# Experts on routed rows, gathered by indirect DMAs, in place of all experts over all tokens

**Profiler page.** The page is one execution under the profiler, slowest core; times in us unless marked ns, Lnnn a source line. Parts: engine busy times, 40 slices in busy tenths (PEclk is TensorE's granted clock), DMA queues, the critical chain, the costliest instruction groups (busy, mean ns, idle before and its releaser), DMA issues. The chain is left out here.

```text
span 1308.1 us, 24673 instructions
## 1 busy us (share of the span) xinstructions
PE 1220.0 (93%) x7168; PEld 1055.2 (81%) x7168; DVE 954.8 (73%) x2018; ACT 701.2 (54%) x1860; POOL 642.5 (49%) x664
## 2 busy tenths in 40 slices
PE   6888879999999999999999999999995999999995
PEld 5767767888888878888878888888884788888885
DVE  3857647767777767677767677677773699999997
ACT  3003236666656756666656666666661555555552
POOL 0600045555666655565746665565542344555452
PEclk9868979999999999999999999999996899999998
DMA  9300011020010121111121020011012011111100
GB/s 280 101 1 1 1 49 23 20 65 26 18 55 20 26 60 26 25 50 25 21 65 25 18 58 18 25 25 25 17 26 81 27 49 48 48 48 48 38 10 33
DMA packets 37039, 53.23 MB, mean 41 GB/s; under 512 B 12368, under 2 KB 21392, under 8 KB 35888
## 3 DMA queue, kind: packets, MB, share of 16 engines
q1 hardware_dynamic: 36912, 51.75, 14.5%
HBM read 50.55 MB, written 1.18 MB: 40 GB/s over the span
## 5 line engine op out<-in xcount | busy, mean ns | idle before, releaser
L936 ACT ACTIVATE a_probs<-ps,a_nbias 128x128 f32<-128x128 f32 (+7 forms) x256 | 192.7, 753 | 156.2 <-DVE a_nbias L1052 155.5
L1064 DVE TENSOR_TENSOR a_pT_l<-ps,a_pT_h 128x512 fp32r<-128x512 f32 x288 | 185.0, 684 | 92.4 <-ACT a_pT_h L946 92.3
L1052 DVE CUSTOM_DVE_ANT_0 ps<-ps,a_mask,a_nqrs 128x128 f32<-128x128 f32 (+7 forms) x256 | 206.6, 821 | 62.6 <-issue 38.4
L805 POOL TENSOR_TENSOR a_qsum<-a_qrot 128x512 f32<-128x512 f32 x64 | 82.3, 1285 | 233.0 <-DVE a_qrot L699 233.0
L946 ACT ACTIVATE a_pT_h<-ps 128x512 fp32r<-128x512 f32 x288 | 159.7, 619 | 11.2 <-PE ps L1214 10.4
L1214 PE MATMUL ps<-ident,a_probs 128*128 128x128 f32 x1152 | 154.9, 274 | 4.8 <-DVE a_pT_l L1064 3.8
L1392 POOL TENSOR_TENSOR m_act_l<-m_act_f,m_act_h 128x512 fp32r<-128x512 f32 x64 | 82.7, 1293 | 150.1 <-ACT m_act_h L1450 150.1
L50 PE MATMUL ps<-a_kT_h,a_qT_h 128*128 128x512 f32 (+3 forms) x384 | 133.5, 348 | 13.0 <-DVE a_qT_l L1039 3.9
L1214 PEld LDWEIGHTS ps<-ident,a_probs 128*128 128x128 f32 x1152 | 130.3, 140 | 18.0 <-DVE a_pT_l L1064 8.0
L51 PE MATMUL ps<-a_kT_l,a_qT_h 128*128 128x512 f32 (+3 forms) x384 | 134.3, 350 | 0.0
L52 PE MATMUL ps<-a_kT_h,a_qT_l 128*128 128x512 f32 (+3 forms) x384 | 133.9, 349 | 0.0
(11 more groups left out here) (206 smaller groups left out, 3231.7 us busy)
## 6 DMA issues: line engine op xcount, KB each, us to landing
a_recip<-recip_rows SPq DMA_DIRECT2D x64, 256.0 KB, 3.6
m_raw<-in_m_w SPq DMA_DIRECT2D x32, 385.0 KB, 3.0
a_wset<-in_a_wset SPq DMA_DIRECT2D x8, 1024.0 KB, 6.0
r_xT<-in_xT SPq DMA_DIRECT2D x1, 1024.0 KB, 5.7
x_tok<-in_x SPq DMA_DIRECT2D x1, 1024.0 KB, 9.4
f_quant<-in_f_up_q SPq DMA_DIRECT2D x1, 1024.0 KB, 11.8
f_scale<-in_f_up_scale SPq DMA_DIRECT2D x2, 512.0 KB, 11.7
f_quant<-in_f_down_q SPq DMA_DIRECT2D x1, 1024.0 KB, 14.3
```

Source lines behind the costliest of these rows:

```text
L936: act.activation(probs[:, s % 2, h, 0:L], score_bank(s, h), ACT.Exp, scale=-1.0, bias=nbias[:, s % 2, h:h + 1], accum_out=total[:, s % 2, ...
L1052: dve.tensor_tensor_reduce(out=score_bank(s, hh), in0=score_bank(s, hh), in1=mask[:, S - L:S], scale=nqrs[:, s % 2, hh:hh + 1], scalar=-MA ...
L1064: dve.tensor_tensor(pT_l[:, u % FBUF, :], turn_bank(("p", s, kt)), pT_h[:, u % FBUF, :].bitcast(F32), ALU.subtract).then_inc(pT_lo, 1)
```

**Starting point.**

| what | value |
|---|---|
| median time | 1308.95 us |
| the profiled execution's own time | 1309.91 us |
| span of its trace | 1308.1 us |
| first DMA of the expert stage issued at | 1001.37 us |
| TensorE busy, whole span | 93% |
| VectorE / ScalarE / GpSimd busy, whole span | 73% / 54% / 49% |
| TensorE busy from 1000 to 1280 us | 273.67 of 280 us, granted clock 0.96 |
| DMA, whole span | 53.23 MB, mean 41 GB/s |

**Reference program.**

```python
logits = x @ gate_w.T + gate_b                      # 1024 x 32
topk_logits, topk_idx = jax.lax.top_k(logits, 4)
topk_weight = jax.nn.softmax(topk_logits, axis=-1)
# for each token and each of its 4 experts (x repeated, sorted by expert):
gate = jax.lax.ragged_dot(xt, w_gate, group_sizes) + b_gate[gid]    # 256 -> 128
up = jax.lax.ragged_dot(xt, w_up, group_sizes) + b_up[gid]          # 256 -> 128
gate = jnp.minimum(gate, 7.0)
up = jnp.clip(up, -7.0, 7.0)
activated = (up + 1.0) * gate * jax.nn.sigmoid(1.702 * gate)
outs = jax.lax.ragged_dot(activated, w_down, group_sizes) + b_down[gid]   # 128 -> 256
y = jnp.sum(outs * topk_weight[..., None], axis=1)
x = _layernorm(x + y)
```

**Patch.** Each token's row (256 values, 32 coefficients and its number) is scattered by indirect DMAs to a region of DRAM rows per expert. The regions and four arrays of sums are first filled from a constant, by DMAs that ScalarE issues at the head of the attention stage. 63 tiles of 128 rows, one for each expert and 31 for what runs over, are loaded and go through plain fp32 matmuls; their weighted results are added to four DRAM arrays by indirect adding DMAs, which are then loaded and summed. The attention stage's closing norm moves into the expert stage and is no longer split; semaphores of earlier stages are cleared for later use. The core of the diff:

```diff
+REGION = S
+DUMMY = NE * REGION
+OVER = NE - 1
+TILES = NE + OVER
+XW = D + NE + 1
+WW = 3 * D + 2 + NE
+YBUF = 4
...
 def attention_stage(...)
         @block.scalar
         def _(act):
+            scratch.prepare(act, d)
...
+class ExpertRows:
+    def __init__(self, nc, ctx):
+        self.x = nc.dram_tensor("expert_rows", (DUMMY + P, XW), F32).ap()
+        self.y = [nc.dram_tensor(f"expert_sums{b}", (S + P, D), F32).ap() for b in range(YBUF)]
+        self.filled = ctx.enter_context(nc.semaphore("e_filled"))
+
+    def prepare(self, act, d):
+        rows = self.x.rearrange("(n p) c -> p n c", p=P)
+        act.dma_start(rows, d["c_empty_row"].rearrange("p (o c) -> p o c", o=1).broadcast_to([P, DUMMY // P + 1, XW]))\
+           .then_inc(self.filled, 16)
+        for y in self.y:
+            zero = d["c_empty_row"][:, 0:D].rearrange("p (o c) -> p o c", o=1).broadcast_to([P, NT, D])
+            act.dma_start(y[0:S, :].rearrange("(t p) c -> p t c", p=P), zero).then_inc(self.filled, 16)
...
 def moe_stage(...)
+        NX, NW = 10, 12
+        LAST4 = TILES - 12
+        def ybuf(i):
+            return i % YBUF if i < LAST4 else 2 + i % 2
...
         @block.sync
+            for i in range(NW):
+                load_weights(i)
+            sp.wait_ge(spread, 16 * NT * TOPK)
+            for i in range(NX):
+                load_rows(i)
+            sp.wait_ge(where_done, 2)
+            for i in range(NX, TILES):
+                load_rows(i)
+                if i - NX + NW < TILES:
+                    load_weights(i - NX + NW)
+            for b in range(2):
+                sp.wait_ge(added[b], 16 * count[b])
+                sp.dma_start(ysum[:, b, :, :], scratch.y[b][0:S, :].rearrange("(t p) n -> p t n", p=P))\
+                  .then_inc(early_loaded[b], 16)
...
         @block.gpsimd
+            norm_in.pool(pool)
...
+            pool.wait_ge(scratch.filled, 16 * (1 + YBUF))
+            pool.wait_ge(slot_done, 1)
+            for t in range(NT):
+                pool.wait_ge(coef_done, t + 1)
+                for k in range(TOPK):
+                    pool.indirect_dma_start(scratch.x, bass.IndirectOffsetOnAxis(slot[:, t, k:k + 1], 0), xa[:, t, :], None)\
+                        .then_inc(spread, 16)
+            for i in range(TILES):
+                b = ybuf(i)
+                pool.wait_ge(y_done, i + 1)
+                if turn[i] >= 1:
+                    pool.wait_ge(added[b], 16 * turn[i])
+                pool.indirect_dma_start(scratch.y[b], bass.IndirectOffsetOnAxis(
+                    xs[:, i % NX, D + NE:XW].bitcast(mybir.dt.uint32), 0), yb[:, b, :], None, compute_op=ALU.add)\
+                    .then_inc(added[b], 16)
...
         @block.scalar
+            def weighted(i):
+                b = ybuf(i)
+                act.wait_ge(down_mm, i + 1)
+                act.wait_ge(weight_done, i + 1)
+                if turn[i] >= 1:
+                    act.wait_ge(added[b], 16 * turn[i])
+                act.activation(yb[:, b, :], y_bank(i), ACT.Copy, scale=weight[:, i % 4:i % 4 + 1]).then_inc(y_done, 1)
+            rows_transposed(0)
+            for i in range(TILES + 2):
+                if i + 1 < TILES:
+                    rows_transposed(i + 1)
+                if i < TILES:
+                    gelu(i)
+                if i >= 2:
+                    weighted(i - 2)
...
         @block.tensor
+            def transpose_rows(i):
+                pe.wait_ge(xs_loaded[i % NX], 16 * (i // NX) + 16)
...
+                for k in range(KD):
+                    last = pe.transpose(xs_bank(i)[:, k * P:(k + 1) * P], xs[:, i % NX, k * P:(k + 1) * P], ident)
+                last.then_inc(xs_tr, 1)
+            def gate_up(i):
...
                 for a in range(2):
                     for k in range(KD):
-                        w = slice(a * D + k * NI, a * D + (k + 1) * NI)
-                        last = split_matmul(pe, ps[:, 2 * (m % 2) + a, :], w_h[:, j, w], w_l[:, j, w],
-                                            xT_h[:, k, cols], xT_l[:, k, cols], k == 0, k == KD - 1)
+                        last = pe.matmul(gu_bank(i)[:, a * P:(a + 1) * P],
+                                         w[:, i % NW, a * D + k * NI:a * D + (k + 1) * NI], xsT[:, i % 2, k, :],
+                                         start=(k == 0), stop=(k == KD - 1))
                 last.then_inc(gu_mm, 1)
+            def down(i):
+                pe.wait_ge(act_done, i + 1)
+                if i >= 2:
+                    pe.wait_ge(y_done, i - 1)
+                pe.matmul(y_bank(i), act_f[:, i % 4, :], w[:, i % NW, 2 * D:3 * D], start=True, stop=True)\
+                  .then_inc(down_mm, 1)
```

More of the change, by code:

```diff
@@ L273, in retention_stage @@
         norm = Norm(nc, ctx, "rn", x_tok, xT_h, xT_l, ident, (ps[:, 6, :], ps[:, 7, :]))
+        spent += [norm.s_stats, norm.s_mv, norm.s_rstd, norm.s_x, norm.s_tr, norm.s_hi, norm.s_lo]
         N_LOADS = 8
@@ L748, in slot @@
                     spread_recip(g, s - 1)
+            for semaphore in spent:
+                sp.sem_clear(semaphore)
             sp.dma_start(mask[:], d["c_mask"]).then_inc(mask_loaded, 16)
@@ L1339, in moe_stage @@
-        x_joined, logit_mm, logit_done, absent_set, best_done, slots_set = (sem(n) for n in (
-            "x_joined", "logit_mm", "logit_done", "absent_set", "best_done", "slots_set"))
+        key, kept = sb("key", [P, NT, NE]), sb("kept", [P, NT, 8])
+        slot = sb("slot", [P, NT, TOPK], mybir.dt.uint32)
+        steps, over, cum, below = sb("steps", [P, NE, 7]), sb("over", [P, NE]), sb("cum", [P, NE]), sb("below", [P, NE])
+        junk = sb("junk", [P, NE])
+        owner, passed, row0, row1 = sb("owner", [P, 1]), sb("passed", [P, 1]), sb("row0", [P, 1]), sb("row1", [P, 1])
@@ L1349, in moe_stage @@
-        norm = Norm(nc, ctx, "mn", x_tok, None, None, ident, (None, None))
-        TPH = HALF // P
-        PER = EPB * NHALF
-        LATER = 2
+        spread = sem("spread")
+        xs_loaded, w_loaded = [sem(f"xs_loaded{j}") for j in range(NX)], [sem(f"w_loaded{j}") for j in range(NW)]
+        xs_tr, xsT_done, gu_mm, gate_done, up_done, up1_done, glu_done, weight_done, act_done = (sem(n) for n in (
+            "xs_tr", "xsT_done", "gu_mm", "gate_done", "up_done", "up1_done", "glu_done", "weight_done", "act_done"))
@@ new lines, in moe_stage @@
+        down_mm, y_done = sem("down_mm"), sem("y_done")
+        added = [sem(f"added{b}") for b in range(YBUF)]
+        early_loaded = [sem(f"early_loaded{b}") for b in range(2)]
+        late_loaded = [sem(f"late_loaded{q}") for q in range(NT // 2)]
+        sum_done, stored = sem("sum_done"), sem("stored")
+        norm = Norm(nc, ctx, "mn", x_tok, None, None, ident, (None, None))
+        LAST4 = TILES - 12
+        def ybuf(i):
+            return i % YBUF if i < LAST4 else 2 + i % 2
+        turn, count = [], [0] * YBUF
@@ L1356, in moe_stage, with x_bank, xs_bank, gu_bank @@
+        for i in range(TILES):
+            turn.append(count[ybuf(i)])
+            count[ybuf(i)] += 1
+        def x_bank(t):
+            return ps[:, t % 4, 0:D]
+        def xs_bank(i):
+            return ps[:, i % 2, 0:D]
+        def gu_bank(i):
+            return ps[:, 2 + i % 2, 0:D]
+        def y_bank(i):
+            return ps[:, 4 + i % 2, 0:D]
         block = ctx.enter_context(nc.Block())
@@ L1361, in _, with load_weights @@
             sp.dma_start(gate_b[:], d["m_gate_b"].broadcast_to([P, NE])).then_inc(gate_loaded, 16)
-            for e in range(EPB):
-                sp.dma_start(raw[:, e, :], d["m_w"][e]).then_inc(w_loaded[e], 16)
+            sp.dma_start(before[:], d["c_before"].rearrange("p (a n) -> p a n", a=2)).then_inc(route_loaded, 16)
+            sp.dma_start(table[:], d["c_route"]).then_inc(route_loaded, 16)
             sp.dma_start(b_down[:], d["m_b_down"]).then_inc(down_loaded, 16)
[L1365 to L1368, removed]
+            def load_weights(i):
+                if i >= NW:
+                    sp.wait_ge(down_mm, i - NW + 1)
+                if i < NE:
+                    sp.dma_start(w[:, i % NW, :], d["m_w"][i]).then_inc(w_loaded[i % NW], 16)
+                else:
+                    e = sp.value_load(where[i - NE:i - NE + 1, 1:2], min_val=0, max_val=NE - 1)
+                    sp.dma_start(w[:, i % NW, :], d["m_w"][bass.ds(e, 1)].rearrange("o p c -> (o p) c"))\
+                      .then_inc(w_loaded[i % NW], 16)
@@ new lines, in load_rows @@
+            def load_rows(i):
+                if i >= NX:
+                    j = i - NX
+                    sp.wait_ge(added[ybuf(j)], 16 * turn[j] + 16)
+                if i < NE:
+                    rows = scratch.x[i * REGION:i * REGION + P, :]
+                else:
+                    r = sp.value_load(where[i - NE:i - NE + 1, 0:1], min_val=0, max_val=DUMMY)
+                    rows = scratch.x[bass.ds(r, P), :]
+                sp.dma_start(xs[:, i % NX, :], rows).then_inc(xs_loaded[i % NX], 16)
```

(212 more changed lines are left out.)

193 lines of the change are left out of this document (86 added, 107 removed).

**After the run.** The kernel now needs 9.7% more time.

The kernel became slower: 1437.07 us median of 4 runs (1432.86 to 1438.8) against 1308.72 us for the kernel before, a ratio of 1.0971 (95% interval 1.0939 to 1.1003).

The account below looks back on a forecast made before the run. Matmuls were taken to pace the old expert stage (about 307 us), and the fill's hold on ScalarE to delay attention: 1309 + 135 (fill) - 15 (expert stage) gives about 1430 us, range 1320 to 1510 us.

Parts of the forecast that it names:

- The fill: Head of attention on ScalarE: 42.2 MB at 280 GB/s takes 151 us, nearly all with ScalarE held; +135 us on the path.
- The expert part: Last stage: 63 tiles at 2.9 us, 183 us, plus head, scatters and closing work; about 290 us, 15 us less than before.
- The head: Routing work opening the expert stage: some 40 us until the coefficients stand, ahead of the scatters.
- The 32 scatters: On GpSimd after the routing head: no row gave a price; 1.5 us allowed each, 48 us.
- after the last add: End of the expert stage: the sums' last adds, reload, norm and store, put at 20 us.
- strongest counter-case: Fill handed over without holding ScalarE, draining beside attention, tiles at 2.3 us: 1309 - 55, about 1255 us; faster given 0.15.

**Why the prediction was right, and where it was wrong.**

**The outcome.** The forecast was 1430 us, and 1437.07 us was measured; the kernel is 9.7% slower. The direction and its cause were foreseen; the nearness of the number is luck. The main cause is that ScalarE, which opens attention, first issues 42.2 MB of DMAs that fill DRAM, one large transfer and four of 1 MB, and stands for 198 us in the issues behind the large one. Attention's first row starts at 362.9 in place of 166.3 us, and its closing norm starts 197.7 us later; the expert part behind it gives only 68.9 us back. With the same five transfers in another order, the large one last, the hold was 14.8 us and the kernel took 1294.36 us, 143 us less than the kernel after and 1.2% less than the kernel before (95% interval 0.9 to 1.5%).

**The fill.** The prediction put the fill at 151 us, from the 280 GB/s of the opening loads, and +135 us on the path. The mechanism was right: a filled queue holds the engine that has more to issue, and attention can't start without ScalarE. With 28.0 of the 42.2 MB, the large transfer cut into six pieces, the hold was 125.9 us, which is nearly in proportion. The step that failed is the rate: the fill moved 197 to 221 GB/s where the loads into SBUF had moved 280, its large transfer needed 193.8 us to land, and the term was +197.7 us, not +135. Why a fill is slower than a load no run shows. The wording was too coarse as well: the large transfer held nobody by itself (0.73 us to issue); what stood was the next issue.

**The expert part.** The prediction took 2.9 us for a tile, adding the durations of TensorE's records one after the other (4.8 us at the durations of earlier records, perhaps half of that at full clock), 183 us for 63 tiles, and 15 us of gain in all. The part from attention's closing norm to the end went from 315.1 to 246.2 us, 69 us less. The step that failed is the sum of durations: records of a matmul overlap. The gate and up products of a tile are eight records of 282 ns in the mean, but take 0.91 us, and a tile took 1.7 us of TensorE's time at full clock (36.34 us busy in 47 us for 253 records, twelve a tile, at a granted clock of 1.00). The tiles took 2.5 us each (156.7 us for 63), and TensorE was not what they waited for: after the first tile it stood 26 us itself, waiting for loaded rows (59.5 us in all, 33.1 of them ahead of the first). So the tiles were 26 us below the forecast. The head was sized too long too: 19.8 us to the first scatter for a forecast of 40. The 32 scatters took 39.5 us until the last one's transfer began, for a forecast of 48. The other way went 5.0 us from there to the first tile, which had no term, and 25.3 us after the last add, for 20.

**Why the sum came out.** Fill and expert part were both mis-sized, by 63 us too little cost and 54 us too little gain. The two errors nearly cancel, so the total is near by luck, not by the precision of its terms.

**The way to the other side.** The prediction's strongest counter-case, a fill that is handed over without a hold and drains beside attention, was not what the kernel does, but issuing the large transfer last made it happen. It was priced at 1255 us, with 54 us of gain and no cost, and gave 1294 us: the expert part gained 70 us, but ScalarE still began 13 us later than before, and draining beside attention is not free. Attention's steps send the softmax's reciprocals to DRAM and back, those trips grew (the stores' waits 191.4 us in place of 88.2), and attention took 40 us more, all of it while the fill drained. So of the fill's 198 us some 183 were the held issue, and 40 came back as traffic once that was gone.

**What paces the tiles.** Shown for the last twelve, in part read from waits for the others. The last twelve, on two sum buffers, waited for adding DMAs: with four buffers they came 2.21 us apart in place of 3.12. The overflow tiles ahead of them went mostly by SyncE, which issues two loads a tile 1.11 us apart, each after a register read: without these reads the tiles came 2.17 us apart, with them 2.28 to 2.39 in four kernels. DMA bandwidth didn't set it: with the overflow weights' bytes left out the traffic fell from about 300 to 131 GB/s and these tiles stayed 2.35 us apart. The first 32 tiles came 2.15 us apart, over GpSimd's 1.85 us an add (1.55 us and a gap of 0.30), and six sum buffers left them at 2.09. The chain of waits there turns on the ten row buffers: an add takes some 7 us to land, only then is its row buffer loaded again, in 5 to 6 us, and 14 tiles take 31.1 us, 2.2 us each. That is read from the chain; no run had more row buffers or fewer.

**What to carry to other kernels.**

Price an engine that issues DMAs by what its own queue still has to move when it issues the next one, and put a long transfer last in the order, behind all that the engine has to issue; in this kernel that order alone was worth 143 us. A fill that then drains in the background can still lengthen the small round trips to DRAM in the stage beside it, as it did here; look for such trips first. Durations of matmul records aren't a sum: take the time from a chain or from busy time over count.

**What was not expected of the hardware.**

- One DMA of 32,896 rows (37,136 KB) was issued in 0.73 us with no DMA of its engine ahead, and in 3.12 us behind 4 MB. In the second case ScalarE then went on computing while 37,136 KB moved for 223.9 us; in the first a further DMA on ScalarE waited, for 182.1 us, while SyncE issued its own in under 1 us. The Trainium skill, "Perfetto Trace Analysis", section "DMA Instruction — HWDGE (DVE, Sync)", has the profiled interval of an issue last until all descriptors are generated. No run here shows the descriptors: whether those of the large transfer were all made in its 0.73 us, and what it is that the next issue stood for, stays open.
- A fill from DRAM to DRAM with rows of 1,156 bytes filled the DMA engines (share 0.9 and over) at 197 to 221 GB/s, where the opening loads moved 276.
- An indirect scatter of 128 rows cost GpSimd 0.96 us and a gap of 0.30 us; an adding one 1.55 us and 0.30 us, and 6.4 us to landing.
